# ScalarE's copies for the adjacency chain dealt among its passes of the nucleus search

## The diff under test

ScalarE's copies of tiles 5 to 10 are cut into eight rounds. Round k scales tile 5+k-2, copies the turned tile 5+k-1 and copies the product of tile 5+k, as far as there are such tiles. One round goes into turn one (behind the third tile's passes), two into each of turns two to four (behind the first and the third tile's), and what is left into turn five (behind the second tile's). ScalarE has three tiles in the first four turns (before: two turns) and four in the last four. The additions to Y are made for tiles 0 to 3 behind the search, 4 to 6 behind the first look below, and 7 to 10 behind the second (before: 0 to 4, 5 to 7, 8 to 10). TensorE's program is the same.

```diff
--- before.py
+++ after.py
@@ -30,7 +30,8 @@
 TOP_BIT = 26
 SEARCH_BITS = 27
 COARSE_BITS = {"A0": 5, "A1": 8}
-SEARCH_A1 = [(2, NT - 3), (6, NT - 4)]
+SEARCH_A1 = [(4, NT - 3), (4, NT - 4)]
+T_ENDS = [4, 7, NT]
 T_BANKS = 5
 LIFT = 2.0 ** 60
 TIES_DVE = {"A0": NT, "A1": NT - 4}
@@ -619,20 +620,31 @@
                 act.activation(E[:, bass.ds(t, 1), :], E[:, bass.ds(t, 1), :], ACT.Exp, bias=nmax[:, bass.ds(t, 1)],
                                scale=-1.0, accum_out=zsum[:, bass.ds(t, 1)]).then_inc(exped, 1)
 
+            def coarse_tile(t, done, place):
+
+                for k, func in enumerate([ACT.Relu, ACT.Sign]):
+                    if place:
+                        act.wait_ge(act_step, done + (2 * place + k - 1))
+                    act.activation(ACT_OUT[:, k, :], E[:, t, :], func, bias=nudged[:, t:t + 1],
+                                   accum_out=[relu_sum, sign_sum][k][:, t:t + 1]).then_inc(act_step, 1)
+
             def coarse(turn0, turns, own, step0):
 
-                n = 2 * (NT - own)
+                n = NT - own
                 with act.Fori(0, turns, 1) as i:
                     act.wait_ge(cand_ready, i + (turn0 + 1))
-                    for k in range(n):
-                        t = own + k // 2
-                        if k >= 2:
-                            act.wait_ge(act_step, i * n + (step0 + k - 1))
-                        act.activation(ACT_OUT[:, k % 2, :], E[:, t, :],
-                                       [ACT.Relu, ACT.Sign][k % 2], bias=nudged[:, t:t + 1],
-                                       accum_out=[relu_sum, sign_sum][k % 2][:, t:t + 1]).then_inc(act_step, 1)
-                act.wait_ge(act_step, step0 + n * turns)
-                return turn0 + turns, step0 + n * turns
+                    for place in range(n):
+                        coarse_tile(own + place, i * (2 * n) + step0, place)
+                return turn0 + turns, step0 + 2 * n * turns
+
+            def coarse_among(turn0, own, step0, after):
+
+                act.wait_ge(cand_ready, turn0 + 1)
+                for place in range(NT - own):
+                    coarse_tile(own + place, step0, place)
+                    for step in after.get(place, []):
+                        step()
+                return turn0 + 1, step0 + 2 * (NT - own)
 
             def strip_of_turned(name):
                 def step(t, b):
@@ -699,10 +711,23 @@
                 PJ["L3a"], None, copy_part(lambda t: UA[:, bass.ds(t, 1), :], 0, D, D),
                 turned_part(lambda c, n: TQH[:, :, bass.ds(c, n)], 1))
             pipeline(act, (0, exp_staged))
-            first_order(S_FIRST, NT)
+            def first_order_slot(k):
+
+                def step():
+                    for lag, part in ((2, scale_g), (1, turned_s), (0, copy_s)):
+                        if S_FIRST <= S_FIRST + k - lag < NT:
+                            part(S_FIRST + k - lag)
+                return step
+
+            slots = iter([first_order_slot(k) for k in range(NT - S_FIRST + 2)])
+            (turns, own), (last_turns, last_own) = SEARCH_A1
             ended = (0, 0)
-            for turns, own in SEARCH_A1:
-                ended = coarse(ended[0], turns, own, ended[1])
+            for turn in range(turns):
+                ended = coarse_among(ended[0], own, ended[1], {
+                    place: [next(slots)] for place in ((0, 2) if turn else (2,))})
+            ended = coarse_among(ended[0], last_own, ended[1], {1: list(slots)})
+            ended = coarse(ended[0], last_turns - 1, last_own, ended[1])
+            act.wait_ge(act_step, ended[1])
             act.wait_ge(projected, PJ["L3a"] + NT)
             act.wait_ge(limit_ready, 2)
             for k, t in enumerate(range(TIES_DVE["A1"], NT)):
@@ -1478,7 +1503,7 @@
                     seq[0] += search(dve_seq, SEARCH_A1, seq[0])
 
                 if name == "A1":
-                    finish_t(0, T_BANKS)
+                    finish_t(0, T_ENDS[0])
                 then(dve.tensor_single_scalar(upper.bitcast(U32), cut.bitcast(U32),
                                               (1 << (TOP_BIT + 1 - COARSE_BITS[name])) - 1, ALU.bitwise_or))
                 then(dve.tensor_scalar(upper, upper, 1.0 + 2.0 ** -23, None, ALU.mult))
@@ -1563,7 +1588,7 @@
                     clear_pads()
                 else:
                     seq[0] = look_below(dve_seq, seq[0])
-                    finish_t(T_BANKS, T_BANKS + 3)
+                    finish_t(T_ENDS[0], T_ENDS[1])
                 then(dve.tensor_tensor(open_, short, over, ALU.max))
                 if name == "A0":
                     then(dve.tensor_tensor(open_, open_, miss, ALU.max))
@@ -1579,7 +1604,7 @@
                     m1 = mass_above(m, 0, strict)
                     m2 = look_below(m, m1)
                     if name == "A1":
-                        finish_t(T_BANKS + 3, NT)
+                        finish_t(T_ENDS[1], T_ENDS[2])
                     m3 = mass_above(m, m2, above)
                     m4 = m3 + 5
                     for k, ins in enumerate([
```

## What the kernel has to compute

```python
S = S + eye(n)
Rf = S / clip(S.sum(axis=1, keepdims=True), 1e-12)
Rb = S / clip(S.sum(axis=0), 1e-12)[:, None]
Xf, Xb, Xa = X, X, X
for s in range(2):
    A = adj_from_feats(Xa, W1, W2, W3)   # softmax over the smallest set of logits that holds 0.9 of the mass, per row
    Xf = Rf @ Xf
    Xb = Rb @ Xb
    Xa = A @ Xa
    Z = Z + (Xf @ U1[s] + Xb @ U2[s] + Xa @ U3[s])
Y = X + Z                                 # then a layer norm
```

## Where the time went without the edit

| what | value |
|---|---|
| time, median of 3 | 1102.63 us |
| profiled execution | 1098.81 us, span 1097.0 us |
| PE, DVE, ACT busy | 900.4, 727.3, 431.5 us |
| ScalarE's copies of tiles 5 to 10 | first starts 750.49, last starts 789.86 us and takes 0.47 |
| ScalarE's copies of one tile there | 0.38, 0.38, 0.47 and 0.48 us; period of a tile 7.12 us |
| ScalarE's first search pass | starts 790.22 us |
| granted clock of TensorE, 760 to 840 us | 1.00 |
| granted clock, 860 to 880 and 880 to 900 us | 0.50 and 0.56 |
| VectorE's look below the cut, first and second | from 896.38 and from 937.67 us |

### Its profile

How to read it: one execution, slowest core, us unless ns; L and a number is a source line. 1 busy time by engine, 2 the same in 40 slices (tenths; PEclk the granted TensorE clock), 3 DMA queues, 4 the chain that set the end, 5 groups by cost and what they waited for, 6 DMA issues and landing times. The chain is left out here.

```text
span 1097.0 us, 13540 instructions
## 1 busy us (share of the span) xinstructions
PE 900.4 (82%) x4599; PEld 728.9 (66%) x4599; DVE 727.3 (66%) x1551; ACT 431.5 (39%) x757; POOL 38.8 (4%) x101
## 2 busy tenths in 40 slices
PE   4998999959899898998678799789999039933885
PEld 3787888849799797998556588667544014412774
DVE  4644478864466545776488632266089999998896
ACT  4203655425333243332553442253478840024433
POOL 0000000000010000000022000010000000000000
PEclk9998999979999999999799899899999569975998
DMA  9100000000000000000221000032211001100001
GB/s 334 57 1 1 24 1 1 1 0 2 1 1 0 20 1 1 0 0 3 74 55 53 1 1 19 1 91 80 79 53 53 26 1 53 53 0 0 1 0 51
DMA packets 42895, 32.67 MB, mean 30 GB/s; under 512 B 3218, under 2 KB 40796, under 8 KB 42844
## 3 DMA queue, kind: packets, MB, share of 16 engines
q1 hardware_dynamic: 42844, 32.02, 9.5%
HBM read 30.63 MB, written 1.39 MB: 29 GB/s over the span
## 5 line engine op out<-in xcount | busy, mean ns | idle before, releaser
L631 ACT ACTIVATE act_out<-e_rows,small 128x1354 f32<-128x1354 f32 x60 | 84.5, 1411 | 15.0 <-DVE small L1442 15.0
L813 PE MATMUL out<-feat,adj_t 128*128 128x256 f32 (+1 forms) x374 | 82.6, 380 | 1.5 <-DVE x_rows L1168 1.5
L813 PEld LDWEIGHTS out<-feat,adj_t 128*128 128x128 f32 x374 | 70.6, 189 | 12.3 <-DVE x_rows L1168 1.9
L998 PE MATMUL scores<-feat_fb,adj_strip 128*128 128x512 f32 x154 | 67.2, 592 | 0.0
L1137 DVE TENSOR_TENSOR strip_lo_buf<-tmp,strip_hi_buf 128x1408 fp32r<-128x1408 f32 x22 | 35.8, 1625 | 33.8 <-ACT strip_hi_buf L503 33.8
L843 PE MATMUL out<-u_rows_a,adj_strip 128*128 128x256 f32 x242 | 55.3, 386 | 0.0
L998 PEld LDWEIGHTS scores<-feat_fb,adj_strip 128*128 128x128 f32 x154 | 29.4, 191 | 37.2 <-issue 37.2
L843 PE MATMUL out<-h_rows,adj_strip 128*128 128x256 f32 x242 | 53.9, 379 | 0.0
L1449 DVE SCALAR_TENSOR_TENSOR tmp<-e_rows,small 128x1354 f32<-128x1354 f32 x32 | 52.0, 1624 | 0.0
L650 ACT ACTIVATE e_strip<-e_rows,small 128x1354 f32 (+1 forms) x22 | 31.3, 1422 | 49.0 <-DVE kept_tile L1722 20.6
L843 PEld LDWEIGHTS out<-u_rows_a,adj_strip 128*128 128x128 f32 x242 | 46.3, 195 | 6.1
(11 more groups left out here) (387 smaller groups left out, 2169.4 us busy)
## 6 DMA issues: line engine op xcount, KB each, us to landing
adj_strip<-in_adjT SPq DMA_DIRECT2D x22, 704.0 KB, 4.7
adj_t<-in_adjT SPq DMA_DIRECT2D x11, 704.0 KB, 12.5
u_weights<-in_L_gnn_U SPq DMA_DIRECT2D x8, 256.0 KB, 4.3
x_rows<-in_x SPq DMA_DIRECT2D x2, 512.0 KB, 4.1
tmp<-in_L_gnn_W_stack SPq DMA_DIRECT2D x2, 512.0 KB, 3.7
out_rows<-y_rows SPq DMA_DIRECT2D x2, 512.0 KB
tmp<-in_L_gnn_U SPq DMA_DIRECT2D x2, 256.0 KB, 3.2
x_rows<-in_x SPq DMA_DIRECT2D x1, 384.0 KB, 6.5
```

Of the source, the lines that this page charges most:

```text
L631: act.activation(ACT_OUT[:, k % 2, :], E[:, t, :], [ACT.Relu, ACT.Sign][k % 2], bias=nudged[:, t:t + 1], accum_out=[relu_sum, sign_sum][k ...
L813: ins = pe.matmul(bank[:, 0:n], AT[:, j, cols(t)], features[:, j, 0:n], start=(j == 0), stop=(j == NT - 1))
L998: pe.matmul(t_bank(t), ADJ[:, (NT + t) % 2, j, :], FG[:, j, :], start=False, stop=False)
```

## On the chip

New time over old: 0.971, so faster.

The changed kernel takes 1068.44 us (median of 4 runs, 1067.76 to 1074.04) where the kernel before takes 1102.88 us: ratio 0.971, 95% interval 0.9683 to 0.9737, so 29 to 35 us less. Ratios and intervals here are estimated over the runs and can differ by some 0.3% from the quotient of the two medians. The profiled execution took 1068.6 us, with a span of 1066.8 us.

The account below looks back on a forecast made before the run. VectorE's path was taken to bound the kernel: its search saves 35 us, less 1 to 4 us for two close meetings with TensorE and a slow clock, the rest unchanged, giving 1069.5 us, range 1066 to 1079.

Parts of the forecast that it names:

- The search: VectorE's search for the cut of the last attention step: 108.9 us instead of 144.1, 35 us less, all on the path.
- The turn lengths: Turns of VectorE's search: four of 14.1 us, one of 13.8 with the last copies, three of 12.9.
- No round of copies waits: ScalarE's copies in the search: TensorE's products, asked for about 7 us before, are ready, so no wait is expected.
- The second product starts near 810 us and meets VectorE closely: Behind the search: last copies end near 810 us instead of 790; two close meetings and a slow clock cost 1 to 4 us.
- the pace of a tile: TensorE's second product, eleven tiles: 28 records each, 48 records in 20 us, so 11.7 us a tile.
- a slow clock at the start: TensorE at the start: included with the two close meetings in the 1 to 4 us taken off the gain.
- The way to slower: Gaps between rounds halve TensorE's clock: rounds 14 us, three turns 28 us, 42 us more, near 1109 us; slower 0.04.

## Review

### Why the prediction was right

It said 1069.5 us, about 33 us less, and the kernel takes 1068.44 us. Main cause: ScalarE no longer works off the whole adjacency chain (the copies between TensorE's products, tile by tile, most of that time spent waiting for TensorE) before its first search pass, so VectorE's wait of 38.54 us for ScalarE's counts in the first turn is gone. With the copies put back ahead of all search passes and all else of the change kept, VectorE waited 40.03 us and the kernel took 1103.6 us, 1.0016 times the time of the one before (0.9991 to 1.0042).

- **The search, eight turns that each count the mass above a candidate, becomes 35 us shorter, 108.9 us in all.** It measured 108.2 instead of 144.1 us, 35.9 less. The turn lengths held: four of 13.8 to 14.3 us with eight tiles on VectorE, 13.5 us for the fifth, then 12.8 to 13.2. VectorE's longest wait for ScalarE, in the fifth turn, is 1.23 us.
- **No round of copies waits.** Held: not one copy shows an idle time before it. A round is the up to four copies dealt into one place, and it reads only what TensorE was asked for before it. ScalarE had 8.5 us of passes and two rounds of about 1.35 us in turns of 14 us, and stood 2.7 to 4.9 us for VectorE's next candidate.
- **The second product starts near 810 us and meets VectorE closely, which costs 1 to 4 us.** The place was right, the size too small: VectorE's two waits for TensorE were 3.95 and 1.54 us, 5.5 us. The start itself was right (810.37 us). One mis-sized term is the pace of a tile, taken as 28 matmul records at 48 records in 20 us, 11.7 us. It is 12.0 us from one tile's first row to the next one's, so the records start 0.43 us apart, and a record of 0.59 us overlaps its neighbours: a stretch counts every record that touches it. The other is the first tile, 15.0 us, because the granted clock stood at 0.50 from 800 to 815 us: with TensorE kept busy ahead of it, the tile took 12.0 us at 1.00. The prediction named a slow clock at the start but gave it no size of its own. With four tiles of 12.0 us and 3.0 us for the clock, the fourth is there at 810.4 + 48.1 + 3.0 = 861.5 us, which is where VectorE went on (861.59).
- **The additions had to move with the chain.** With tiles 0 to 4 added behind the search as before, VectorE waited 15.5 instead of 5.5 us for TensorE, and the kernel took 1077.8 us. The new places avoid a cost of 10 us that the later chain would bring; without the dealing they and the new split gave nothing.
- **What sets the time behind the search.** Starting the second product 2.8 us sooner, by moving the last copies ahead one tile, cut the stretch from the search to the scan of the ties by 2.9 us. Keeping TensorE busy with useless products before it cut the first tile from 15.0 to 12.0 us and the stretch by 2.4 us. Both together were not tried.
- **The way to slower: a clock at half would stretch the rounds to 14 us and three turns to 28.** The clock did fall to half, twice, and the rounds lost nothing by it. In turn two TensorE had stood 2.51 us for a copy, the granted clock was 0.66 from 765 to 770 us, and a product took 3.64 instead of 1.88 us. From 770 to 790 us, where each round came with a whole S @ H, the clock stood at 1.00. Then every S @ H was made, TensorE stood 3.54 us, and the clock was at 0.50 from 795 us on; two more products took 3.78 us each. All three were done at least 1.9 us before the copies that read them. So the condition of this way came true in part, but the slow stretches held so little work that no round got longer; the price was the 3.0 us of the second product's first tile.

The sum for the stretch is -35.9 + 5.5 + 0.2 = -30.2 us in the traces. The medians say -34.4, with an interval from -29 to -35. The 4 us between them come from which executions are compared: the kernel before took 1096.9 to 1104.8 us in 13 runs, and its profiled one, 1098.81 us, lies 4 us below the median of 1102.88 us, while the profiled one of the changed kernel lies at its median. So it is partly luck that the point of the forecast came within 1.1 us: the waits were 1.5 to 4.5 us dearer than it allowed.

### What to carry to other kernels

Where one engine has a chain of copies and also its share of a counted loop, putting the whole chain first makes the other engine wait for its full length; dealt in rounds that fit into the slack of each turn (here 2.7 us of copies into 5.6 us), with each round needing only what the round before asked for, it cost no wait in the four turns with that slack, and 1.23 us in the fifth turn, which had less. Then look at what the chain feeds: it now ends later, so place its readers by the new arrival times, from the first row of one tile to the first row of the next. TensorE, which waits while the chain is dealt, began its next stage at the low clock here, 3.0 us on its first tile; allow for that in the arrival times.

### What the runs showed of the hardware that was not expected

TensorE's first tile of the second product took 15.0 us, the most of it at a granted clock of 0.50, the lower of its two levels (1.2 of 2.4 GHz), where the next tiles took 12.0 us at 1.00. Ahead of it lay only short idle times, 3.54, 2.68 and 5.96 us, with a product of 3.78 us behind each of the first two. With useless products in those gaps the clock stayed at 1.00, and the same tile took 12.0 us. The Trainium skill ("TensorE: Matmul & The Clock Gate", section "What's actually happening") says that the throttled state is the default and activity releases it. Both traces agree: the clock rose to 1.00 again while TensorE worked on the first tile (0.50 from 810 to 815 us, 1.00 from 820 us), and with the gaps filled it stood at 1.00 from 785 to 830 us.
